# Making q's and k's two parts straight from PSUM, with q's factor in its weights, and taking the row maximum ahead of the reciprocal

## The chip, the cores and the metric
One Trainium2 chip, eight cores. Each core runs the same program on one of the eight images; the weights are shared and each core reads its own copy of them. The time of a run is that of the slowest core, in microseconds (us) on the device. The engines of a core are TensorE (PE in the profile, with PEld for its weight loads), VectorE (DVE), ScalarE (ACT), GpSimd (POOL) and SyncE (SP), which here only issues DMAs.

## The reference
Two attention blocks on x of shape (8, 512, 32, 32), float32, one behind the other. Each is

```
xn   = group_norm(x, 32 groups) * w + b
q,k,v = 1x1 convolutions of xn (+ bias), 8 heads of 64 channels, 1024 positions
attn = softmax(q^T k / 8)                      # per head, 1024 x 1024
h    = attn v, heads side by side
x    = x + 1x1 convolution of h (+ bias)
```

## The kernel before
Float32 accuracy is had from TensorE's faster formats by splitting a number in two: a high part (the value rounded to a narrower format, fp32r) and a low part (the value less its high part). A product is then the sum of three: high x high, high x low, low x high.

Per layer: group norm makes `xn` in two parts. The projections follow: q and k of a head are one 128-row product (64 rows of q, 64 of k), in two halves of 512 positions, so a layer has 16 such pieces, numbered i = 2h + half. Head 0's two and v for all heads are made ahead of the attention loop, the others inside it.

The attention loop runs over g = 0 to 63 (+3), one g for a tile of 128 query rows of a head (8 to a head). An engine does for its iteration g, in a fixed order written out by hand:

- PE: transposes of tile g-3 (line 937), scores of tile g (line 920) into one of two PSUM pairs, a piece of 3 products of a coming q/k half (line 857), and, at g mod 4 = 2, the product of four tiles' probabilities with v (lines 956 to 971; its fp16 products, line 961, read `pair_t`). A q/k half takes four pieces, from g mod 4 = 2 to g mod 4 = 1; it lies in one PSUM bank, `ps_qk`.
- ScalarE: the high part of the transposed tile g-3 twice (`probs_high`, line 537), the exponential of tile g-1 (line 526; tile g too where g mod 4 = 2, so none where it is 3), and in some iterations: `qk_out` (line 482, g mod 4 = 1: bias and factor, PSUM to `qk_full`), `qk_high` (line 493, one iteration later, `qk_full` to `qk_part`), `copy_out`, `out_high` and `weight_high` (line 459, g mod 4 = 0).
- VectorE: `probs_low` twice (line 731), `out_sum` (line 754, g mod 4 = 0), `row_inverse` of tile g-1 (line 725, the reciprocal of the row sum), `row_max` of tile g (line 719), `weight_low` (line 743).
- POOL: `qk_low` (line 402, `qk_full` less its high part), `normalise` (line 375, probabilities times the reciprocal), `split_pair` (lines 387 and 390: two fp16 parts of the tile's first 256 columns), `split_out` (line 415).
- SP: `flip_pair`, a transposing DMA of those two parts to `pair_t` (line 305), `put_qk`, five DMAs that lay a finished q/k half out for the scores (lines 270 and 274), and loads of raw weights (line 280).

Weights come in units of 128x512; each is split by `weight_high` and `weight_low` before use. `SPLIT_AT` says in which iteration: units of q/k at g = 4, 12, 20, 28, 36, 44 and, in layer 0, 52; units of the output projection at 24, 32, 40 and 48. The rest of layer 0's weights and unit 0 of each layer are split on POOL. The factor 1/8 for q is applied in `qk_out`: `qk_scale` holds 1/8 for q's rows and 1 for k's, and `qk_shift` the bias times it.

The semaphores in play: `s_qk` (a half is in PSUM), `s_qkfull`, `s_qkhigh`, `s_qklow`, `s_kput` and `s_qput` (its transfers have landed), `s_plow` (the transposed bank is free), `s_exp`, `s_inv`, `s_norm`. PE waits for `s_qkfull` of the half before it starts the next one (line 855).

Of the kernel before, what the change touches and what calls it, by code (L numbers as in the profile page):

```python
# [79 lines left out]
def attention_blocks(nc, x, weights, small, consts, out):  # L80
    ctx = ExitStack()
    with ctx:
# [15 lines left out]
        qk_full = sb("qk_full", [P, HALF])  # L98
# [70 lines left out]
        s_qkfull = sem("s_qkfull")  # L169
# [69 lines left out]
        def unit_parts(i):  # L239

            kind, at = USES[i]
            return wqk[:, at % 2] if kind == "qk" else wvp[:, at]

# [89 lines left out]
        def _(pool):  # L333
# [36 lines left out]
            for n in range(N):  # L370
# [28 lines left out]
                def qk_low(i):  # L399

                    pool.wait_ge(s_qkhigh, 16 * n + i + 1)
                    nc.gpsimd.tensor_tensor(qk_part[:, 1, :], qk_full[:, :], qk_part[:, 0, :].bitcast(F32),  # L402
                                            ALU.subtract).then_inc(s_qklow, 1)

# [14 lines left out]
                qk_low(0)  # L419
                v_last(0)  # L420
                v_last(1)
                qk_low(1)
                weight_low(n, 0)
                for g in range(G + LAG):
                    if qk_piece(g - 1) and qk_piece(g - 1)[2] == 3 * CT:
                        qk_low(qk_piece(g - 1)[0])
                    if 1 <= g <= G:
                        normalise(g - 1)
                        split_pair(g - 1)
                    if g in SPLIT_OUT_AT:  # L430
                        split_out(SPLIT_OUT_AT[g], s_ptwo, G * n + g)
# [13 lines left out]
        def _(act):  # L445
# [8 lines left out]
            def weight_high(n, i):  # L454


                s = i % RAW
                act.wait_ge(s_raw[s], 16 * (UNITS // RAW * n + raw_ahead[s] + i // RAW + 1))
                nc.scalar.activation(unit_parts(i)[:, 0, :], raw[:, s, :], ACT.Copy).then_inc(s_whigh, 1)
# [15 lines left out]
            for n in range(N):  # L475
                def qk_out(i):

                    act.wait_ge(s_qk, 16 * n + i + 1)
                    if i:

                        act.wait_ge(s_qklow, 16 * n + i)
                    nc.scalar.activation(qk_full[:, :], qk_bank(i), ACT.Identity, bias=qk_shift[:, n, i // 2:i // 2 + 1],  # L482
                                         scale=qk_scale[:, :]).then_inc(s_qkfull, 1)

                def qk_high(i):

                    act.wait_ge(s_qkfull, 16 * n + i + 1)
                    if i:

                        s, k, count = (i - 1) // 2 % 2, (i - 1) % 2, HEADS // 2 * n + (i - 1) // 4 + 1  # L490
                        act.wait_ge(s_kput[s][k], K_PUTS * count)
                        act.wait_ge(s_qput[s][k], Q_PUTS * count)
                    nc.scalar.activation(qk_part[:, 0, :], qk_full[:, :], ACT.Copy).then_inc(s_qkhigh, 1)  # L493
# [67 lines left out]
                qk_out(0)  # L561
                qk_high(0)
                v_one(0)
                qk_out(1)
# [10 lines left out]
                for g in range(G + LAG):  # L575
# [4 lines left out]
                    if qk_piece(g - 1) and qk_piece(g - 1)[2] == 3 * CT:  # L580
                        qk_high(qk_piece(g - 1)[0])
                    if 1 <= g <= G and not exp_early(g - 1):
                        exp(g - 1)
                    if qk_piece(g) and qk_piece(g)[2] == 3 * CT:
                        qk_out(qk_piece(g)[0])
# [21 lines left out]
        def _(dve):  # L607
# [43 lines left out]
            def gn_low(m, ct, *parts):  # L651

                for part in parts or (0, 1):
# [5 lines left out]

            nc.vector.memset(minus_half[:, :], -0.5).then_inc(s_half, 1)  # L660
# [13 lines left out]
            dve.wait_ge(s_whigh, 1)  # L674
            nc.vector.tensor_tensor(unit_parts(FIRST_NEXT)[:, 1, :], raw[:, FIRST_NEXT % RAW, :],
                                    unit_parts(FIRST_NEXT)[:, 0, :].bitcast(F32), ALU.subtract).then_inc(s_wlow, 1)
# [21 lines left out]
            for n in range(N):  # L698
# [37 lines left out]
                def weight_low(i):  # L736

                    dve.wait_ge(s_whigh, units_done(n, i))
                    if i == 1:

                        dve.wait_ge(s_wlow, units_done(n, 0))
                    parts = unit_parts(i)
                    nc.vector.tensor_tensor(parts[:, 1, :], raw[:, i % RAW, :], parts[:, 0, :].bitcast(F32),
                                            ALU.subtract).then_inc(s_wlow, 1)
# [18 lines left out]

                for t in range(KD):
                    v_minus_one(t)
                for t in range(KD, QT):
                    v_low(t)
                for g in range(G + LAG):
                    if g >= LAG:
                        probs_low(g - LAG, 0)  # L770
                        probs_low(g - LAG, 1)
                    if g in SUM_AT:
                        out_sum(SUM_AT[g])
                    if 1 <= g <= G and not exp_early(g - 1):
                        row_inverse(g - 1)
                    if g < G:
                        row_max(g)
                    if exp_early(g):
                        row_inverse(g)
                    if g in SPLIT_AT and (n < N - 1 or SPLIT_AT[g] < FIRST_NEXT):  # L780
                        weight_low(SPLIT_AT[g])
# [40 lines left out]
        def _(pe):  # L822
# [22 lines left out]
            for n in range(N):  # L845
                def project_qk(i, lo, hi):
# [5 lines left out]
                    if lo == 0:  # L852

                        pe.wait_ge(s_qkfull, 16 * n + i)
# [69 lines left out]
                def transpose(g):  # L924

                    pe.wait_ge(s_norm, G * n + g + 1)
                    if g == 0:

                        pe.wait_ge(s_qkfull, 16 * n + 2)
# [47 lines left out]
                def project_out(j, lo, hi):  # L977
# [5 lines left out]
                    if lo == 0:  # L983
                        if j == 0:

                            pe.wait_ge(s_qkfull, 16 * n + 16)
# [152 lines left out]
```

## Time and profile before

| | us |
|---|---|
| median of 3 runs | 546.5 |
| lowest run | 546.2 |
| profiled execution | 544.47 |
| its span (first to last instruction, slowest core) | 542.5 |
| spans of its eight cores | 538.8 to 542.5 |

The profiled execution is of the slowest core. The loop of layer 0 lies from about 46 to 258 us, that of layer 1 from about 309 to 521. The clock granted to TensorE was 0.996 to 1.000 of full speed on all cores. A busy PE is not PE at its peak, since a matmul's end is modelled; starts can be relied on.

### The profile page before, as it was taken

What the parts mean: (1) busy time and instruction counts of PE and PEld (TensorE: products, weight loads), DVE (VectorE), ACT (ScalarE), POOL (GpSimd) and SP (SyncE); (2) the same over time, 40 slices, a digit from 0 to 9 for tenths busy, and PEclk for the clock granted to TensorE, in tenths of its full rate; (3) what the DMA queues carried; (4) which work ended last, traced back from release to release, by engine and by line L of the source; (5) the groups of instructions that cost most, each with busy time, mean ns of one, the idle gap of its engine ahead of it and who ended that gap; (6) DMA issues with size and microseconds to landing.
All of it is one profiled execution on the core that took longest, in us unless ns stands there. A gap on an engine that the chain in (4) does not pass through costs nothing.

```text
span 542.5 us, 8506 instructions; the slowest of 8 cores (538.8 to 542.5 us)
## 1 busy us (share of the span) xinstructions
PE 504.6 (93%) x2656; PEld 374.7 (69%) x2656; DVE 382.7 (71%) x692; ACT 382.5 (70%) x721; POOL 407.8 (75%) x490
## 2 busy tenths in 40 slices
PE   1999899999999999999989989999999999999997
PEld 1777677767666767677668867776766666676675
DVE  3844777777777777886483377777777787778743
ACT  2366788788878888876224587888888878888730
POOL 1654978888888888888353377888888888888830
PEclk9999999999999999999989999999999999999999
DMA  7044747556565765631000747655575565455214
GB/s 235 28 84 131 128 100 123 108 122 126 123 121 114 126 122 119 121 60 39 11 0 14 201 87 118 103 121 100 119 133 103 112 106 100 97 98 97 48 29 148
DMA packets 91292, 55.26 MB, mean 102 GB/s; under 512 B 73072, under 2 KB 73200, under 8 KB 91248
## 3 DMA queue, kind: packets, MB, share of 16 engines
q1 hardware_dynamic: 90816, 54.29, 49.8%
q8 instruction: 22, 0.36, 0.3%
q10 hardware_dynamic: 432, 0.42, 0.3%
q14 instruction: 22, 0.18, 0.1%
HBM read 10.65 MB, written 2.10 MB: 23 GB/s over the span
## 4 chain that ended last, share of the span: by engine, by line
PE 48%; POOL 23%; DVE 13%; ACT 7%; issue 5%; DMA 2%; POOLq 0%; SPq 0%; ACTq 0%
POOL probs L375 8%; PE ps_s L920 8%; PE ps_t L937 8%; PE ps_qk L857 6%; PE ps_s L1010 5%; POOL pair L390 5%; PE ps_pv L956 5%; PE ps_s L868 4%; DVE probs_t_low L731 4%; PE ps_s L896 3%; POOL pair L387 3%; DVE neg_max L719 3%; PE ps_pv L967 3%; ACT probs L526 3%; POOL va L415 3%
## 5 line engine op out<-in xcount | busy, mean ns | idle before, releaser
L526 ACT ACTIVATE probs<-ps_s,neg_max 128x1024 f32<-128x1024 f32 x128 | 143.1, 1118 | 51.5 <-DVE neg_max L719 50.1
L375 POOL TENSOR_SCALAR probs<-probs,row_inv 128x1024 f32<-128x1024 f32 x128 | 144.3, 1127 | 34.6 <-DVE row_inv L725 25.8
L719 DVE TENSOR_REDUCE neg_max<-ps_s 128x1 f32<-128x1024 f32 x128 | 154.5, 1207 | 0.0
L920 PE MATMUL ps_s<-k_lh,q_parts 128*128 128x512 f32 x512 | 149.4, 413 | 4.5 <-issue 4.0
L731 DVE TENSOR_TENSOR probs_t_low<-ps_t,probs_t 128x384 f16<-128x384 f32 x256 | 130.2, 550 | 17.8 <-ACT probs_t L537 15.1
L537 ACT ACTIVATE probs_t<-ps_t 128x384 fp32r<-128x384 f32 x256 | 111.2, 488 | 26.4 <-PE ps_t L937 25.3
L937 PE MATMUL ps_t<-cst,probs 128*128 128x128 f32 x768 | 109.5, 278 | 11.9 <-DVE probs_t_low L731 10.9
L937 PEld LDWEIGHTS ps_t<-cst,probs 128*128 128x128 f32 x768 | 86.2, 140 | 48.1 <-issue 31.9
L920 PEld LDWEIGHTS ps_s<-k_lh,q_parts 128*128 128x128 f32 x512 | 86.9, 189 | 20.0 <-issue 7.1
L857 PE MATMUL ps_qk<-xn,wqk 128*128 128x512 f32 x336 | 95.0, 393 | 0.0
L390 POOL TENSOR_TENSOR pair<-probs,pair 128x256 f16<-128x256 f32 x128 | 86.5, 676 | 10.7
L725 DVE RECIPROCAL row_inv<-row_sum 128x1 f32<-128x1 f32 x128 | 20.9, 163 | 78.6 <-ACT probs L526 78.0
L857 PEld LDWEIGHTS ps_qk<-xn,wqk 128*128 128x128 f32 x336 | 62.9, 188 | 14.7 <-ACT qk_full L482 0.6
L387 POOL TENSOR_SCALAR pair<-probs 128x256 f16<-128x256 f32 x128 | 58.9, 460 | 11.2
L415 POOL TENSOR_TENSOR va<-head_out,va 64x512 fp32r<-64x512 f32 x32 | 40.7, 1273 | 17.5 <-ACT va L557 15.2
L956 PE MATMUL ps_pv<-probs_t,va 128*128 128x512 f32 x192 | 49.1, 391 | 0.0
L402 POOL TENSOR_TENSOR qk_part<-qk_full,qk_part 128x512 fp32r<-128x512 f32 x32 | 40.8, 1276 | 8.1 <-ACT qk_part L493 6.2
L956 PEld LDWEIGHTS ps_pv<-probs_t,va 128*128 128x128 f32 x192 | 35.9, 188 | 8.5 <-issue 0.6
L1010 PE MATMUL ps_s<-va,wvp 128*128 128x512 f32 x150 | 38.3, 401 | 1.3 <-POOL va L415 1.0
L451 ACT ACTIVATE xn<-xin,g_shift,g_scale 128x512 fp32r<-128x512 f32 x16 | 12.2, 807 | 30.6 <-DVE g_shift L648 30.6
L1010 PEld LDWEIGHTS ps_s<-va,wvp 128*128 128x128 f32 x150 | 27.0, 188 | 8.9 <-POOL va L415 1.8
L548 ACT ACTIVATE head_half<-ps_pv,par 64x512 f32<-64x512 f32 x32 | 22.0, 687 | 9.8 <-PE ps_pv L971 9.1
(72 smaller groups left out, 520.8 us busy)
## 6 DMA issues: line engine op xcount, KB each, us to landing
k_lh<-qk_part SPq DMA_DIRECT2D x64, 128.0 KB, 2.3
q_parts<-qk_part SPq DMA_DIRECT2D x32, 256.0 KB, 3.1
q_parts<-qk_part SPq DMA_DIRECT2D x64, 128.0 KB, 3.2
raw<-weights SPq DMA_DIRECT2D x31, 256.0 KB, 2.9
pair_t<-pair SPq DMA_TRANSPOSE x128, 2.5
out<-xin SPq DMA_DIRECT2D x8, 256.0 KB, 2.1
xin<-x SPq DMA_DIRECT2D x3, 512.0 KB, 9.8
xin<-x SPq DMA_DIRECT2D x2, 256.0 KB, 5.5
```

Of the source, the lines that this page charges most:

```text
L375: nc.gpsimd.tensor_scalar(probs[:, s, :], probs[:, s, :], row_inv[:, g % 4:g % 4 + 1], PROB_SCALE, ALU.mult, ALU.mult).then_inc(s_norm, 1)
L387: nc.gpsimd.tensor_scalar(pair[:, s, 0, :], probs[:, s, 0:CD], 1.0, 1.0, ALU.mult, ALU.mult).then_inc(s_pone, 1)
L390: nc.gpsimd.tensor_tensor(pair[:, s, 1, :], probs[:, s, 0:CD], pair[:, s, 0, :], ALU.subtract).then_inc(s_ptwo, 1)
L526: nc.scalar.activation(probs[:, g % LAG, :].rearrange("p (b n) -> p b n", b=2), ps_s[:, b:b + 2, :], ACT.Exp, bias=neg_max[:, g % 4:g % 4 ...
L537: nc.scalar.activation(probs_t[:, KB * b:KB * b + KB, q:q + P], ps_t[:, b, 0:P * KB].rearrange("p (k q) -> p k q", k=KB), ACT.Copy).then_i ...
L719: nc.vector.reduce_max(neg_max[:, g % 4:g % 4 + 1], ps_s[:, b:b + 2, :], AX.XY, negate=True).then_inc(s_max, 1)
L731: nc.vector.tensor_tensor(probs_t_low[:, KB * b:KB * b + KB, q:q + P], ps_t[:, b, 0:P * KB].rearrange("p (k q) -> p k q", k=KB), probs_t[: ...
L857: last = nc.tensor.matmul(ps_qk[:, :], wqk[:, h % 2, w, P * (j % CT):P * (j % CT) + P], xn[:, v, j % CT, HALF * k:HALF * k + HALF], start= ...
L920: last = nc.tensor.matmul(ps_s[:, b + k, :], q_parts[:, w, s, P * qt:P * qt + P], k_lh[:, s, HALF * k:HALF * k + HALF], start=w == 0, stop ...
L937: last = nc.tensor.transpose(ps_t[:, b, P * k:P * k + P], probs[:, g % LAG, P * c:P * c + P], ident)
L956: nc.tensor.matmul(ps_pv[:, :], v_view[:, h, kt, :], probs_t[:, kt, :], start=kt == 0, stop=False)
L1010: mm = nc.tensor.matmul(bank, wvp[:, o, w, P * ct:P * ct + P], a_view[:, ct, v, HALF * k:HALF * k + HALF], start=i in firsts, stop=i in lasts)
```

## The change
- `qk_full` and `qk_out` go. `qk_high` (ScalarE) reads the PSUM bank, adds the bias and writes the high part at once, in the iteration in which `qk_out` stood (g mod 4 = 1). `qk_low` moves from POOL to VectorE, to the head of the iteration g mod 4 = 2: one instruction, PSUM bank plus bias, less the high part. What waited for `s_qkfull` waits for `s_qklow`.
- q's factor goes to its weights. A unit of q/k is now split by two instructions on ScalarE (q's columns with the factor, k's without) and two on VectorE, each of half the size. The split of a layer's unit 0 moves from POOL to VectorE, behind the last `v_low`.
- In VectorE's iteration `row_max(g)` comes ahead of `row_inverse(g-1)`.

```
-    qk_full = sb("qk_full", [P, HALF])
+    def q_or_k(unit, s):
+        return unit.rearrange("p (c s m) -> p c s m", s=2, c=CT)[:, :, s, :]
 # POOL
-    def qk_low(i):
-        pool.wait_ge(s_qkhigh, 16 * n + i + 1)
-        nc.gpsimd.tensor_tensor(qk_part[:, 1, :], qk_full[:, :], qk_part[:, 0, :].bitcast(F32),
-                                ALU.subtract).then_inc(s_qklow, 1)
-    qk_low(0)
-    v_last(0)
-    v_last(1)
-    qk_low(1)
-    weight_low(n, 0)
+    for t in range(KD):
+        v_last(t)
     for g in range(G + LAG):
-        if qk_piece(g - 1) and qk_piece(g - 1)[2] == 3 * CT:
-            qk_low(qk_piece(g - 1)[0])
 # ScalarE
-    nc.scalar.activation(unit_parts(i)[:, 0, :], raw[:, s, :], ACT.Copy).then_inc(s_whigh, 1)
+    high = unit_parts(i)[:, 0, :]
+    if USES[i][0] == "qk":
+        nc.scalar.activation(q_or_k(high, 0), q_or_k(raw[:, s, :], 0), ACT.Copy, scale=SCALE)
+        nc.scalar.activation(q_or_k(high, 1), q_or_k(raw[:, s, :], 1), ACT.Copy).then_inc(s_whigh, 1)
+    else:
+        nc.scalar.activation(high, raw[:, s, :], ACT.Copy).then_inc(s_whigh, 1)
-    def qk_out(i):
...
     def qk_high(i):
-        act.wait_ge(s_qkfull, 16 * n + i + 1)
+        act.wait_ge(s_qk, 16 * n + i + 1)
         if i:
...
-        nc.scalar.activation(qk_part[:, 0, :], qk_full[:, :], ACT.Copy).then_inc(s_qkhigh, 1)
+        nc.scalar.activation(qk_part[:, 0, :], qk_bank(i), ACT.Identity,
+                             bias=qk_shift[:, n, i // 2:i // 2 + 1]).then_inc(s_qkhigh, 1)
     for g in range(G + LAG):
-        if qk_piece(g - 1) and qk_piece(g - 1)[2] == 3 * CT:
-            qk_high(qk_piece(g - 1)[0])
         if 1 <= g <= G and not exp_early(g - 1):
             exp(g - 1)
         if qk_piece(g) and qk_piece(g)[2] == 3 * CT:
-            qk_out(qk_piece(g)[0])
+            qk_high(qk_piece(g)[0])
 # VectorE
+    def weight_low(n, i):
...
+        if USES[i][0] == "qk":
+            nc.vector.scalar_tensor_tensor(q_or_k(low, 0), q_or_k(raw_i, 0), SCALE, q_or_k(high, 0), ALU.mult,
+                                           ALU.subtract)
+            nc.vector.tensor_tensor(q_or_k(low, 1), q_or_k(raw_i, 1), q_or_k(high, 1), ALU.subtract).then_inc(s_wlow, 1)
+        else:
+            nc.vector.tensor_tensor(low, raw_i, high, ALU.subtract).then_inc(s_wlow, 1)
+    def qk_low(i):
+        dve.wait_ge(s_qkhigh, 16 * n + i + 1)
+        nc.vector.scalar_tensor_tensor(qk_part[:, 1, :], qk_bank(i), qk_shift[:, n, i // 2:i // 2 + 1],
+                                       qk_part[:, 0, :].bitcast(F32), ALU.add, ALU.subtract).then_inc(s_qklow, 1)
+    qk_low(0)
     for t in range(KD):
         v_minus_one(t)
-    for t in range(KD, QT):
+    for t in range(KD, 4):
         v_low(t)
+    qk_low(1)
+    for t in range(max(4, KD), QT):
+        v_low(t)
+    weight_low(n, 0)
     for g in range(G + LAG):
+        if qk_piece(g - 1) and qk_piece(g - 1)[2] == 3 * CT:
+            qk_low(qk_piece(g - 1)[0])
         if g >= LAG:
             probs_low(g - LAG, 0)
             probs_low(g - LAG, 1)
         if g in SUM_AT:
             out_sum(SUM_AT[g])
+        if g < G:
+            row_max(g)
         if 1 <= g <= G and not exp_early(g - 1):
             row_inverse(g - 1)
-        if g < G:
-            row_max(g)
         if exp_early(g):
             row_inverse(g)
 # PE, in project_qk, transpose (g == 0) and project_out (j == 0)
-    pe.wait_ge(s_qkfull, ...)
+    pe.wait_ge(s_qklow, ...)
```

## Rows read from the trace of the kernel before

**Rows 1.** The page, part 1: busy us, share of the span, instructions.
```profile
PE 504.6 (93%) x2656; PEld 374.7 (69%) x2656; DVE 382.7 (71%) x692; ACT 382.5 (70%) x721; POOL 407.8 (75%) x490
```

**Rows 2.** Timeline of PE: start us, length us, line, what [idle before <-releaser].
```profile
187.71 0.82 PE L937 MATMUL ps_t<-cst,probs 128*128 128x128 f32 x6
188.28 1.18 PE L920 MATMUL ps_s<-k_lh,q_parts 128*128 128x512 f32 x4
...
191.57 0.85 PE L857 MATMUL ps_qk<-xn,wqk 128*128 128x512 f32 x3
192.92 0.92 PE L937 MATMUL ps_t<-cst,probs 128*128 128x128 f32 x6 [0.49 <-DVE probs_t_low L731]
...
194.61 0.85 PE L857 MATMUL ps_qk<-xn,wqk 128*128 128x512 f32 x3
...
196.68 0.61 PE L961 MATMUL ps_pv<-pair_t,v_two 128*128 128x512 f16 x2
...
200.74 0.82 PE L937 MATMUL ps_t<-cst,probs 128*128 128x128 f32 x6
201.75 1.16 PE L920 MATMUL ps_s<-k_lh,q_parts 128*128 128x512 f32 x4 [0.19 <-issue]
```

**Rows 3.** Timeline of all engines, same stretch: DVE, ScalarE (ACT) and POOL.
```profile
188.76 1.02 DVE L731 TENSOR_TENSOR probs_t_low<-ps_t,probs_t 128x384 f16<-128x384 f32 x2
...
189.70 0.67 DVE L754 SCALAR_TENSOR_TENSOR head_out<-ps_pv,head_half 64x512 f32<-64x512 f32 x1
...
190.38 0.16 DVE L725 RECIPROCAL row_inv<-row_sum 128x1 f32<-128x1 f32 x1
...
190.46 1.21 DVE L719 TENSOR_REDUCE neg_max<-ps_s 128x1 f32<-128x1024 f32 x1
...
190.64 1.13 POOL L375 TENSOR_SCALAR probs<-probs,row_inv 128x1024 f32<-128x1024 f32 x1
190.94 0.62 ACT L459 ACTIVATE wqk<-raw 128x512 fp32r<-128x512 f32 x1
...
191.59 0.71 DVE L743 TENSOR_TENSOR wqk<-raw,wqk 128x512 fp32r<-128x512 f32 x1
...
192.23 1.01 DVE L731 TENSOR_TENSOR probs_t_low<-ps_t,probs_t 128x384 f16<-128x384 f32 x2
192.65 0.68 POOL L390 TENSOR_TENSOR pair<-probs,pair 128x256 f16<-128x256 f32 x1
...
193.29 0.78 ACT L482 ACTIVATE qk_full<-ps_qk,qk_shift,qk_scale 128x512 f32<-128x512 f32 x1
...
197.51 1.27 POOL L402 TENSOR_TENSOR qk_part<-qk_full,qk_part 128x512 fp32r<-128x512 f32 x1
```

**Rows 4.** The source line of the transposing DMA: issue to landing.
```profile
DMA to landing us min/median/max: 2.4/2.5/5.0
```

**Rows 5.** Groups of DVE: count, busy us, mean ns, idle before.
```profile
L761 DVE SCALAR_TENSOR_TENSOR xin<-ps_s,par,xin 128x512 f32<-128x512 f32 x14 | 10.2, 745 | 18.2 <-PE ps_s L1010 18.2
L712 DVE TENSOR_TENSOR va<-ps_s,va 128x512 fp32r<-128x512 f32 x12 | 8.3, 692 | 14.9 <-ACT va L512 14.9
```

**Rows 6.** Timeline at 59 us; then source lines, ns min/median/max.
```profile
59.37 1.13 POOL L375 TENSOR_SCALAR probs<-probs,row_inv 128x1024 f32<-128x1024 f32 x1
...
59.94 1.09 DVE L743 TENSOR_TENSOR wqk<-raw,wqk 128x512 fp32r<-128x512 f32 x1
...
L387 POOL TENSOR_SCALAR pair<-probs x128: 404/406/803, 51.9 to 519.2; 128x256 f16<-128x256 f32 x128
...
L731 DVE TENSOR_TENSOR probs_t_low<-ps_t,probs_t x256: 539/549/559, 54.5 to 521.7; 128x384 f16<-128x384 f32 x128
...
L743 DVE TENSOR_TENSOR wqk<-raw,wqk x13: 691/721/1360, 59.9 to 454.6; 128x512 fp32r<-128x512 f32 x13
```

**Rows 7.** Timeline where layer 0's loop begins: PE and DVE.
```profile
46.86 2.20 PE L857 MATMUL ps_qk<-xn,wqk 128*128 128x512 f32 x9
47.27 0.69 DVE L712 TENSOR_TENSOR va<-ps_s,va 128x512 fp32r<-128x512 f32 x1 [2.03 <-ACT va L512]
```

More of the change, by code:

```diff
@@ L168, in attention_blocks @@
         s_qk = sem("s_qk")
-        s_qkfull = sem("s_qkfull")
         s_qkhigh = sem("s_qkhigh")
@@ L475, in _, with qk_high @@
             for n in range(N):
-                def qk_out(i):
+                def qk_high(i):
                     act.wait_ge(s_qk, 16 * n + i + 1)
[L479 to L485, printed above, removed]
-                    act.wait_ge(s_qkfull, 16 * n + i + 1)
                     if i:
@@ L558, in out_high @@
                                          ACT.Copy).then_inc(s_ohigh, 1)
-                qk_out(0)
                 qk_high(0)
                 v_one(0)
-                qk_out(1)
                 v_one(1)
@@ L658, in gn_low @@
                                             ALU.subtract).then_inc(s_xlow, 1)
+            def weight_low(n, i):
+                dve.wait_ge(s_whigh, units_done(n, i))
+                if i == 0:
+                    dve.wait_ge(s_wlow, units_done(n - 1, UNITS - 1))
+                raw_i, high, low = raw[:, i % RAW, :], unit_parts(i)[:, 0, :].bitcast(F32), unit_parts(i)[:, 1, :]
+                if USES[i][0] == "qk":
[4 more added lines that the diff above has]
+                    nc.vector.tensor_tensor(low, raw_i, high, ALU.subtract).then_inc(s_wlow, 1)
             nc.vector.memset(minus_half[:, :], -0.5).then_inc(s_half, 1)
@@ L672, in _ @@
             gn_stats(0, 1)
-            dve.wait_ge(s_whigh, 1)
-            nc.vector.tensor_tensor(unit_parts(FIRST_NEXT)[:, 1, :], raw[:, FIRST_NEXT % RAW, :],
-                                    unit_parts(FIRST_NEXT)[:, 0, :].bitcast(F32), ALU.subtract).then_inc(s_wlow, 1)
+            weight_low(-1, FIRST_NEXT)
             gn_low(0, 0, 0)
@@ L734, in probs_low @@
                                             ALU.subtract).then_inc(s_plow, 1)
[L736 to L744, printed above, removed]
+                def qk_low(i):
+                    dve.wait_ge(s_qkhigh, 16 * n + i + 1)
+                    nc.vector.scalar_tensor_tensor(qk_part[:, 1, :], qk_bank(i), qk_shift[:, n, i // 2:i // 2 + 1],
+                                                   qk_part[:, 0, :].bitcast(F32), ALU.add, ALU.subtract).then_inc(s_qklow, 1)
                 def out_sum(k):
@@ L780, in _ @@
                     if g in SPLIT_AT and (n < N - 1 or SPLIT_AT[g] < FIRST_NEXT):
-                        weight_low(SPLIT_AT[g])
+                        weight_low(n, SPLIT_AT[g])
                     if g == PARTIAL_AT:
@@ L852, in project_qk @@
                     if lo == 0:
-                        pe.wait_ge(s_qkfull, 16 * n + i)
+                        pe.wait_ge(s_qklow, 16 * n + i)
                     for j in range(lo, hi):
@@ L927, in transpose @@
                     if g == 0:
-                        pe.wait_ge(s_qkfull, 16 * n + 2)
+                        pe.wait_ge(s_qklow, 16 * n + 2)
                         pe.wait_ge(s_coef, CT * (n + 1))
@@ L984, in project_out @@
                         if j == 0:
-                            pe.wait_ge(s_qkfull, 16 * n + 16)
+                            pe.wait_ge(s_qklow, 16 * n + 16)
                         if j == 1:
```

## The prediction

> **What bounds the kernel now.** I read the page's busy shares first: PE is busy for 93% of the span, the others for 70 to 75% [rows 1], so PE time and the holes in it are what a change can move. The totals don't say where the holes are. PE's own timeline does, in the attention loop, where the work repeats every four row tiles. I call the four iterations 0, 1, 2, 3 (g mod 4), T0 the start of the transposes (line 937) of iteration 0, and count in us from T0. In the period shown, T0 is 187.71, and the next is 200.74: 13.03 [rows 2]. PE goes without a stop from T2 (192.92, +5.21) to the next T0 (7.82), and has one hole, 0.66 ahead of T2 (line 857 starts at 191.57, its three products take 0.69; the transposes come at 192.92, released by DVE line 731) [rows 2]. Without it a period is 12.37. A second, smaller hole is the scores of a head's first tile: 201.75, 1.01 behind their T0 where 0.57 is usual, 0.44 late [rows 2], because k's last half is still on its way: POOL's line 402, which makes its low part, ran as late as 197.51 [rows 3].
>
> The other engines' timelines of the same stretch show what makes the first hole: DVE's queue has no gap. Probs_low 188.76, out_sum 189.70, row_inverse 190.38, row_max 190.46, weight_low 191.59, probs_low 192.23 [rows 3]; its first half is done 0.55 later, and T2 comes at 192.92. So T0 to T2 = 1.05 (PE to ScalarE to DVE) + the DVE string 3.47 + 0.69 = 5.21. This is the loop that sets the period: T0, DVE's string, T2, then 7.82 of PE work to the next T0.
>
> Two more paths lie close under it, and the change touches both. (a) The first q/k product of iteration 2 (194.61, T0+6.90, T2+1.69) waits for its PSUM bank. ScalarE's line 482 frees it at 193.29+0.78 = T0+6.36: slack 0.54 less 0.05 of signal [rows 2, 3]. (b) The fp16 products, line 961, at 196.68 (T0+8.97) need the transposed pair of iteration 3's tile: row_inverse 190.38, POOL 190.64, its last step 192.65 done at 193.33, then 2.5 for the transfer [rows 3, 4] = 195.83. Slack 0.85.
>
> **The change part by part.**
>
> 1. *Low part of q, k from POOL to DVE, read from PSUM; bank held until it is done.* 32 instructions of 1.27 leave POOL (197.51's row [rows 3]); POOL gets no faster where it counts, since path (b) is set by when row_inverse lets it start. ScalarE loses 32 of its two passes (0.78 the first, the second unneeded); it has idle time anyway. DVE gains 32 instructions that the trace doesn't have. Bounds: 0.69 (line 712, same shape, one PSUM input) and 0.75 (line 761, the same operation with a pointer scalar) [rows 5]; I take 0.69 to completion, 0.62 of queue. It costs by its place, ahead of iteration 2's probs_low. DVE then does: D = start of probs_low of iteration 1 (T0+4.52 now); row_max at D+0.94 (spacing 188.76 to 189.70); 1.13 later (190.46 to 191.59) row_inverse; 0.08 later qk_low, at D+2.15; done D+2.84 [rows 3]. PE may start Q2 at D+2.89. ScalarE's part is ready: it runs behind exp, at T0+5.58 to 6.36. Now Q2 starts at T0+6.90 = D+2.38. So path (a) becomes the bound: PE waits 0.5 more in every period that makes q and k, and all of its queue behind it (the rest of the head's sum, T3) with it. On DVE itself probs_low waits behind qk_low, about 0.6, which the time up to T3 covers.
>
> 2. *Row maximum ahead of the reciprocal.* Between the same neighbours, the string from T0 to D is as long as before: nothing gained at the hole. In iteration 1 and 2 DVE no longer waits for exp, which is idle time of an engine that has it to spare. But the reciprocal of iteration 3's tile moves from T0+2.67 to T0+3.80 (one row_max, 1.13). Path (b) goes with it: POOL starts at T0+4.06 instead of 2.93, the pair is ready 2.4 to 2.7 later (190.64 to 193.33 is 2.69, in which line 387 was stretched; see 3), lands after 2.5: T0+8.95 to 9.25 [rows 3, 4]. With path (a)'s delay line 961 is at T0+9.5, so (b) stays just hidden there, but binds where there is no Q2.
>
> 3. *q's factor in the weights: two instructions for one on ScalarE and DVE, in six periods of a layer.* From the spacings, 0.06 to 0.12 longer. The larger question is a collision that the trace shows at this very line: DVE's line 743 (both inputs in SBUF) started at 59.94, while POOL's line 375 ran from 59.37 to 60.50, and ended 0.53 after that, 1.09 long instead of 0.69 [rows 6]; over the run it goes up to 1.36, and POOL's line 387 from 0.41 to 0.80, when weight_low came first, while line 731, with an input in PSUM, keeps 0.54 to 0.56 whatever POOL does [rows 6]. Now the reciprocal and weight_low start together: POOL's 1.13 us multiplication would begin at T0+4.06, weight_low at about T0+3.95 (ScalarE's half begins at 190.94, T0+3.23, and takes 0.62 [rows 3]). If DVE is first, POOL is held 0.5 and (b) reaches T0+9.45: no loss. If POOL is first, or gets in between the two halves, D moves by 1.0. I take it that the single instruction (four periods with an output weight) escapes and the pair is caught half the time.
>
> The Trainium skill (SBUF — State Buffer, section on the two separate sides) says that whichever of DVE with two SBUF inputs and GpSimd starts first holds the shared port for the whole instruction. By that rule the trace agrees, and it would make either order a full block: with every weight_low caught the result is the third case below. The same page's rule leaves the new qk_low free of it, as one input lies in PSUM.
>
> 4. *weight_low of a layer's first unit from POOL to DVE, behind the last v_low.* PE's first q/k products at 46.86 wait for it. DVE's last v_low is at 47.27 [rows 7]; 0.62 and then 0.75 for the two halves give 48.65: PE idles 1.8 there. The exp chain behind is latency bound and absorbs some (row_max of tile 0 is only 0.7 later); bounds 0.7 and 2; I take 1.3 per layer.
>
> 5. *The late k half.* qk_low is done at T0+7.4 instead of about 11 (197.51+1.27, less 187.71). Its five transfers on SP's queue stand behind the transposing transfer of iteration 0's tile, and can start about 1 us earlier than now; that transfer itself goes later by the reciprocal's 1.1. The 0.44 at each head start goes. Behind it DVE's string is next, so where a weight_low follows, nothing is won.
>
> **Sum.** A period with q/k weights: T0 to D 4.52+0.1, to Q2 2.89, Q2 to the next T0 6.13 (194.61 to 200.74 [rows 2]): 13.64, +0.6; caught by the collision 14.6, +1.6; mean +1.1, six per layer: 6.6. With an output weight: the same less 0.1 (one of the two holes goes): +0.5, four per layer: 2.0. Without weights (two): D at T0+3.9, but line 961 waits for (b) at T0+9.1; period 9.1+4.06 = 13.15 against 12.37+0.4: +0.4, 0.8. The last three, without q/k products: line 961 could go at 8.97-0.69 = 8.28, (b) gives 9.1 to 9.4: +0.8 each, 2.4. Start 1.3. Together 13 per layer, 26 in all. The profiled execution took 544.5 (span 542.5, 2.0 around it); it becomes 570.5. The median before is 546.5, 2.0 above it, so the forecast is 572.
>
> **Rivals.**
> - *No collision*: 6x0.6 instead of 6x1.1, so 10 per layer; 566. For it: DVE is ahead by 0.1 in my count. Against: the pair leaves a gap in the middle, and such stretches are in the trace now.
> - *POOL first nearly always*: ten periods of +1.5, 20 per layer; 586. Decides if ScalarE's half of the weight ends later than T0+4.0.
> - *The waits stay hidden*: if DVE's string has slack that I don't see (qk_low in the time in which DVE waited for exp), Q2 is late by 0.1 to 0.2 only, the head-start holes close, and the start costs 1: 2 to 4 us, 549. Against it: DVE's starts are back to back from 188.76 to 192.23.
> - *Faster, the other side*: POOL's queue, 1.27 shorter per period, and ScalarE's, 0.6 shorter, free the loop, and both holes (0.66 and half of 0.44) close: 11 periods x 0.8 x 2 = 18 less, 528. It decides if T2 waits in truth for ScalarE or POOL, not for DVE's queue. The releaser in the row of 192.92 is DVE line 731, and DVE's string is not shortened by anything here.
> - *The change doesn't do what it says* (the factor or the split compiled to something else): no sign; inside the rest.
>
> **How the numbers follow.** Forecast 0.40, no collision 0.27, POOL first 0.18, hidden 0.11, faster 0.04. The range 555 to 590 takes in the first three with their bounds (qk_low at 0.75 adds 0.06 x 14 x 2 = 2; the start 0.7 to 2 is 1 us either way per layer; path (b) 0.3 a period). 2%, 11 us, is about what a measurement tells from no change: slower than 557.4 holds the first three except a small part: 0.84; within 2% 0.12; faster 0.04.
>
> **What the new profile would show.** PE's first q/k product of iteration 2 (line 857's group) with a wait of some 0.5, released by DVE's new PSUM subtraction, 14 times a layer; the hole ahead of T2 still there, 0.7 or more, and larger where POOL's multiplication is beside weight_low, whose halves then last over 0.5; POOL's wait for row_inverse larger; no late scores at head starts; a hole of 1.8 ahead of the first q/k products of a layer; DVE's wait for exp ahead of its reciprocals much smaller; periods of 13.6 to 14.6. Wrong I would be if DVE's string from T0 to D got shorter than 4.5, or if PE's wait for qk_low isn't there.

## The result, and the profile after

The changed kernel takes 575.95 us in the median, against 546.2: a ratio of 1.0552 (95% interval 1.0535 to 1.0569; the two medians alone give 1.0544), 30 us slower. Forecast were 572 and a range of 555 to 590. The profiled execution has a span of 573.7 on its slowest core (before: 542.5). Times and ratios here and below leave out executions in which cores of one half of the chip had a lower granted clock (the 546.5 of the table further up counts one); of e1 and f1, where half were such, I give the remaining times and no ratio.

The changed kernel's page, part 1 (busy us, share of the span, instructions) and part 4 (the chain that ended last, by engine):

```profile
PE 508.4 (89%) x2656; PEld 373.9 (65%) x2656; DVE 407.7 (71%) x742; ACT 367.6 (64%) x705; POOL 364.5 (64%) x456
...
POOL 41%; PE 23%; issue 22%; DVE 9%; DMA 2%; ACT 2%; POOLq 0%; SPq 0%
```

PE has the same work (2656 instructions) and 89% in place of 93% [rows 1]: its busy time is 3.8 longer, and the other 27 of the 31 us are holes. Part 5 of the two pages, PE's transposes and q/k products with the idle time ahead of them, before (lines 937, 857) and changed (938, 858), tells where:

```profile
L937 PE MATMUL ps_t<-cst,probs 128*128 128x128 f32 x768 | 109.5, 278 | 11.9 <-DVE probs_t_low L731 10.9
L857 PE MATMUL ps_qk<-xn,wqk 128*128 128x512 f32 x336 | 95.0, 393 | 0.0
...
L938 PE MATMUL ps_t<-cst,probs 128*128 128x128 f32 x768 | 108.8, 277 | 30.6 <-DVE probs_t_low L729 18.3
L858 PE MATMUL ps_qk<-xn,wqk 128*128 128x512 f32 x336 | 97.3, 399 | 10.7 <-DVE qk_part L737 7.4
```

The holes ahead of the transposes have grown by 18.7 us, and those ahead of the q/k products, of which there were none, are 10.7. The engines that lost work, POOL and ScalarE, are idler, and yet POOL is now 41% of the chain that ended last. That is no contradiction: it has fewer instructions, but those that are left start later, and others wait for them.

The list of waits of the changed kernel (engine, line, who was waited for: us in total, times, longest):

```profile
POOL probs L377 <- DVE row_inv L723: 114.2, 45, 16.1
...
DVE row_inv L723 <- ACT probs L515: 38.1, 30, 1.5
...
PE ps_qk L858 <- DVE qk_part L737: 7.2, 14, 0.7
...
PE ps_pv L962 <- DMA pair_t<-pair: 4.6, 5, 2.3
```

VectorE waits 38 us for the exponential ahead of its reciprocals, half of the 78 before; this is what the swap was able to give. POOL waits 114 us for the reciprocals. PE has a wait for the new low part of q and k that wasn't there, and one for the pair's transfer. The longest of the latter, 2.3, is a single place in layer 1 (g = 54): the transfer landed 4.1 behind its issue instead of 2.4 to 2.5, and behind the hole, from 515 to 518, the granted clock was 0.50 (1.2 GHz). That period takes 16.43, where five of the eight cores need 13.2. Three cores have such a hole, the two slowest among them; the forecast has no term for it.

The period whose like was shown of before, [rows 2, 3] (g = 44 to 47, a unit of q/k weights in its iteration 0). Timeline of the changed kernel: start us, length us, engine, line. Line 938 is the transposes, 858 the q/k products; on DVE 729 is probs_low, 748 out_sum, 717 row_max, 723 row_inverse, 654 and 656 the two halves of weight_low, 737 qk_low; 377 is POOL's multiplication.

```profile
199.07 0.82 PE L938 MATMUL ps_t<-cst,probs 128*128 128x128 f32 x6
...
200.13 1.02 DVE L729 TENSOR_TENSOR probs_t_low<-ps_t,probs_t 128x384 f16<-128x384 f32 x2
...
201.07 0.67 DVE L748 SCALAR_TENSOR_TENSOR head_out<-ps_pv,head_half 64x512 f32<-64x512 f32 x1
...
201.66 1.21 DVE L717 TENSOR_REDUCE neg_max<-ps_s 128x1 f32<-128x1024 f32 x1
...
202.80 0.14 DVE L723 RECIPROCAL row_inv<-row_sum 128x1 f32<-128x1 f32 x1
...
203.04 1.36 POOL L377 TENSOR_SCALAR probs<-probs,row_inv 128x1024 f32<-128x1024 f32 x1 [2.04 <-DVE row_inv L723]
203.05 0.44 DVE L654 SCALAR_TENSOR_TENSOR wqk<-raw,wqk 128x256 fp32r<-128x256 f32 x1
203.42 1.25 DVE L656 TENSOR_TENSOR wqk<-raw,wqk 128x256 fp32r<-128x256 f32 x1
...
204.59 1.01 DVE L729 TENSOR_TENSOR probs_t_low<-ps_t,probs_t 128x384 f16<-128x384 f32 x2
...
205.28 0.92 PE L938 MATMUL ps_t<-cst,probs 128*128 128x128 f32 x6 [1.49 <-DVE probs_t_low L729]
...
206.65 0.15 DVE L723 RECIPROCAL row_inv<-row_sum 128x1 f32<-128x1 f32 x1
206.72 0.73 DVE L737 SCALAR_TENSOR_TENSOR qk_part<-ps_qk,qk_shift,qk_part 128x512 fp32r<-128x512 f32 x1
...
207.60 0.94 PE L858 MATMUL ps_qk<-xn,wqk 128*128 128x512 f32 x3 [0.47 <-DVE qk_part L737]
...
213.83 0.81 PE L938 MATMUL ps_t<-cst,probs 128*128 128x128 f32 x6
```

T0 is 199.07 and the next one 213.83: 14.76 against 13.03. Read it from T0 on. Probs_low, out_sum and row_max follow one another as before, the reciprocal comes last, at T0+3.73. POOL starts at T0+3.97 and is at once beside weight_low: the first half (203.05) passes, POOL goes ahead behind it, and the second half (203.42) lasts 1.25 where it needs 0.41. So probs_low starts at T0+5.52, T2 is at T0+6.21 (5.21 before), then row_max, reciprocal and qk_low follow, qk_low ends at 207.45, and PE's first q/k product is at 207.60, T0+8.53: it was 6.90.

A period with an output weight, whose weight_low is one instruction. Its T0 is 185.44, the next one 199.07: 13.63.

```profile
189.16 0.14 DVE L723 RECIPROCAL row_inv<-row_sum 128x1 f32<-128x1 f32 x1
...
189.33 0.69 DVE L658 TENSOR_TENSOR wvp<-raw,wvp 128x512 fp32r<-128x512 f32 x1
189.41 1.60 POOL L377 TENSOR_SCALAR probs<-probs,row_inv 128x1024 f32<-128x1024 f32 x1 [2.21 <-DVE row_inv L723]
...
191.06 0.87 PE L938 MATMUL ps_t<-cst,probs 128*128 128x128 f32 x6 [0.90 <-POOL probs L377]
...
192.86 0.96 PE L858 MATMUL ps_qk<-xn,wqk 128*128 128x512 f32 x3
```

Here weight_low (189.33, 0.69) keeps its length and POOL's multiplication is held for it: 1.60 instead of 1.13. T2 waits for POOL and is at T0+5.62; the same period of before (g = 40) had it at 5.40. The first q/k product starts at T0+7.42, 0.06 behind the end of qk_low (192.07 and 0.73 long), so it is the bank that sets the end here too. But it is only 0.11 later behind T2 than before (1.80, it was 1.69), since T2 is late itself.

Source lines of the changed kernel, ns min/median/max: the halves of weight_low and POOL's multiplication.

```profile
L654 DVE SCALAR_TENSOR_TENSOR wqk<-raw,wqk x16: 415/440/564, 12.3 to 479.5; 128x256 fp32r<-128x256 f32 x16
...
L656 DVE TENSOR_TENSOR wqk<-raw,wqk x16: 411/1251/1254, 12.6 to 479.8; 128x256 fp32r<-128x256 f32 x16
...
L377 POOL TENSOR_SCALAR probs<-probs,row_inv x128: 1112/1122/1603, 54.4 to 549.3; 128x1024 f32<-128x1024 f32 x128
```

Of the sixteen second halves the median is 1251, the least 411: thirteen lie in the loops, and by their rows eleven of these, all from g = 12 on, are caught, not half of them. The other two are those of g = 4, where POOL starts 0.38 behind the first half: there the halves last 0.56 and 0.41, and POOL is held (1.43). POOL's 1603 is the other order, with the single instruction.

The beginning of layer 0's loop, to be laid beside [rows 7]:

```profile
48.30 0.69 DVE L710 TENSOR_TENSOR va<-ps_s,va 128x512 fp32r<-128x512 f32 x1 [2.03 <-ACT va L501]
48.91 0.41 DVE L654 SCALAR_TENSOR_TENSOR wqk<-raw,wqk 128x256 fp32r<-128x256 f32 x1
49.24 0.42 DVE L656 TENSOR_TENSOR wqk<-raw,wqk 128x256 fp32r<-128x256 f32 x1
...
49.71 1.66 PE L858 MATMUL ps_qk<-xn,wqk 128*128 128x512 f32 x6 [1.66 <-DVE wqk L656]
```

PE's first q/k products wait 1.66 for weight_low's second half behind the last v_low, and the same in layer 1.

### The profile page after: what moved, and what is told of

Same layout as the page of the kernel before. It is cut to its first block, busy times and chain, and to the rows that moved or that the text cites. A ratio compares the mean times of both kernels' runs of the same rounds, so it can differ in the third digit from the quotient of the medians.

```text
span 573.7 us, 8476 instructions; the slowest of 8 cores (568.9 to 573.7 us)
## 1 busy us (share of the span) xinstructions
PE 508.4 (89%) x2656; PEld 373.9 (65%) x2656; DVE 407.7 (71%) x742; ACT 367.6 (64%) x705; POOL 364.5 (64%) x456
## 4 chain that ended last, share of the span: by engine, by line
POOL 41%; PE 23%; issue 22%; DVE 9%; DMA 2%; ACT 2%; POOLq 0%; SPq 0%
POOL probs L377 20%; POOL pair L392 11%; POOL pair L389 7%; PE ps_s L1011 5%; PE ps_s L897 4%; PE ps_t L938 3%; DVE neg_max L717 2%; DVE probs_t_low L729 2%; POOL va L411 2%; PE ps_qk L858 2%; PE ps_s L869 2%; PE ps_s L921 2%; PE ps_pv L957 2%; DMA xin<-x 2%; PE ps_pv L968 1%
## 5 line engine op out<-in xcount | busy, mean ns | idle before, releaser
L377 POOL TENSOR_SCALAR probs<-probs,row_inv 128x1024 f32<-128x1024 f32 x128 | 150.6, 1176 | 121.7 <-DVE row_inv L723 113.8
L858 PE MATMUL ps_qk<-xn,wqk 128*128 128x512 f32 x336 | 97.3, 399 | 10.7 <-DVE qk_part L737 7.4
L392 POOL TENSOR_TENSOR pair<-probs,pair 128x256 f16<-128x256 f32 x128 | 86.3, 675 | 10.7
L858 PEld LDWEIGHTS ps_qk<-xn,wqk 128*128 128x128 f32 x336 | 60.9, 188 | 33.5 <-issue 10.9
L389 POOL TENSOR_SCALAR pair<-probs 128x256 f16<-128x256 f32 x128 | 52.2, 407 | 11.2
L723 DVE RECIPROCAL row_inv<-row_sum 128x1 f32<-128x1 f32 x128 | 19.6, 153 | 38.2 <-ACT probs L515 38.2
L968 PE MATMUL ps_pv<-probs_t_low,v_short 128*64 128x512 f16 x192 | 27.5, 395 | 0.0
```

The costliest lines, as they stand in the source:

```text
L377: nc.gpsimd.tensor_scalar(probs[:, s, :], probs[:, s, :], row_inv[:, g % 4:g % 4 + 1], PROB_SCALE, ALU.mult, ALU.mult).then_inc(s_norm, 1)
L389: nc.gpsimd.tensor_scalar(pair[:, s, 0, :], probs[:, s, 0:CD], 1.0, 1.0, ALU.mult, ALU.mult).then_inc(s_pone, 1)
L392: nc.gpsimd.tensor_tensor(pair[:, s, 1, :], probs[:, s, 0:CD], pair[:, s, 0, :], ALU.subtract).then_inc(s_ptwo, 1)
L858: last = nc.tensor.matmul(ps_qk[:, :], wqk[:, h % 2, w, P * (j % CT):P * (j % CT) + P], xn[:, v, j % CT, HALF * k:HALF * k + HALF], start= ...
```

## The experiments

Twelve kernels ran. Percentages are the ratio to the kernel before, measured beside it on the same chip; us are medians. Code is cut to the lines that matter.

**e1, reciprocal first again** (all else as changed; in each of VectorE's iterations):

```
-                    if g < G:
-                        row_max(g)
                     if 1 <= g <= G and not exp_early(g - 1):
                         row_inverse(g - 1)
+                    if g < G:
+                        row_max(g)
```

> The changed kernel with the reciprocal ahead of the row maximum again, all else as changed. Theory (the swap moves the reciprocal of iteration 3's tile behind a row maximum, so that POOL's multiplication starts beside weight_low and is in the way of its second half): the multiplication starts about 1.1 us earlier, periods with q/k weights go from 14.7 to about 13.9, those with output weights stay or get 0.3 longer as qk_low now waits behind the row maximum and the exponential; some 10 us less in all, 566. Rival 1 (the two-piece weight split costs by itself, wherever POOL is): no more than 3 us less, 573 or more. Rival 2 (only the wait for the PSUM bank counts): the same or slower, 576 to 580.

Measured: 569.4 and 569.5, 6.5 below the changed kernel. The collision is milder, as its source line for the second half shows:

```profile
L656 DVE TENSOR_TENSOR wqk<-raw,wqk x16: 418/617/619, 14.5 to 479.4; 128x256 fp32r<-128x256 f32 x16
```

The median is 617 ns instead of 1251. The gain is less than the 10 expected: with the reciprocal first, VectorE waits for the exponential ahead of qk_low, and PE's waits for the bank grow from 7.2 us in 14 to 16.1 us in 26. So the swap had two sides, one of which paid.

**e2, one instruction per weight unit** (the root of 1/8 on q's and k's weights and on both biases; the scores are the same):

```
-  nc.vector.scalar_tensor_tensor(q_or_k(low, 0), q_or_k(raw_i, 0), SCALE, q_or_k(high, 0), ALU.mult, ALU.subtract)
-  nc.vector.tensor_tensor(q_or_k(low, 1), q_or_k(raw_i, 1), q_or_k(high, 1), ALU.subtract).then_inc(s_wlow, 1)
+  nc.vector.scalar_tensor_tensor(low, raw_i, SCALE ** 0.5, high, ALU.mult, ALU.subtract).then_inc(s_wlow, 1)
```

(On ScalarE, too, one instruction takes the place of two.)

> The changed kernel with one factor, the root of 1/8, on both q's and k's weights and biases, so that a unit is split by one instruction on ScalarE and one on VectorE; order of maximum and reciprocal as changed. Theory (POOL gets in between the two halves of weight_low, which alone makes the periods with q/k weights 14.7 and not 13.6 as those with output weights): 13 such periods lose about 1.0 each, 562 to 564. Rival (POOL's multiplication would come first or hold the single instruction too): 574 to 577.

Measured: 564.66, +3.48% (3.25 to 3.71). As expected by the theory, 11 less than the changed kernel. The periods with q/k weights from g = 12 on take 13.7 to 14.0 instead of 14.7 to 15.0, and the others stay as long as in the changed kernel, but for a few tenths. In its timeline VectorE's single instruction comes first by 0.08 and POOL is the one that is held, as it is with every weight unit from g = 12 on:

```profile
198.33 0.69 DVE L651 SCALAR_TENSOR_TENSOR wqk<-raw,wqk 128x512 fp32r<-128x512 f32 x1
198.41 1.59 POOL L377 TENSOR_SCALAR probs<-probs,row_inv 128x1024 f32<-128x1024 f32 x1 [2.04 <-DVE row_inv L719]
```

The single instruction has two inputs in SBUF just as each half had; only the gap between the two is gone.

**e3, both undone.**

> Both: reciprocal first again and one factor for q's and k's weights. Theory: once either of the two is undone the collision is gone, so the second brings little: 563 to 566, what is left above before being PE's wait for qk_low and the start of each layer. Rival (the two costs are separate and add): 550 to 555.

Measured: 567.42, +3.94% (3.67 to 4.21). No sum of two gains: it is even 2.8 above e2. Once weight_low is one instruction, row maximum first is the better order of the two in the changed kernel. The periods that make q and k are 0.3 to 0.6 longer than e2's (those with q/k weights 14.09 in the mean, e2 13.79), as the bank wait hangs on this order; only the last three of a layer are shorter.

**e4, unit 0's weight_low ahead of the last v_low.**

```
-                for t in range(max(4, KD), QT):
+                for t in range(max(4, KD), QT - 1):
                     v_low(t)
                 weight_low(n, 0)
+                v_low(QT - 1)
```

> The changed kernel with weight_low of a layer's unit 0 ahead of the last v_low on VectorE instead of behind it. Theory (PE's hole of 1.7 ahead of the first q/k products of each layer is made by this place): the hole goes, 1 to 1.8 us per layer are won, 572.5 to 574. Rival (the loop's first exponentials are the limit there, the hole is cover): no change, 575 to 576.

Measured: 572.6, +4.88% (4.60 to 5.15): 3.4 less than changed, 1.7 per layer, as much as the hole. In the traces (median of the cores) the first T0 of a layer (g = 4) lies 9.56 behind the start of its last v product, in both layers, against 11.52 in the changed kernel and 9.85 before.

**b1, the kernel before with the swap alone.**

> The kernel before with only the swap: row maximum ahead of the reciprocal. Theory: the string of VectorE up to iteration 1's probs_low is as long as before, but POOL's multiplication of iteration 3's tile starts 1.1 later, and with POOL's queue as full as before (the low part of q and k still there) the transfer of the pair and the transposes of iteration 2 come late: 0.3 to 0.6 more a period, 555 to 562. Rival (VectorE's wait for the exponential was the cost): 535 to 543.

Measured: 560.7, +2.86% (2.56 to 3.15). The swap by itself costs 15 to 16 us, with q and k made as before. Its timeline at a unit of q/k weights (line 743 weight_low, 375 POOL's multiplication, 937 the transposes of iteration 2):

```profile
170.06 0.15 DVE L725 RECIPROCAL row_inv<-row_sum 128x1 f32<-128x1 f32 x1
...
170.25 0.69 DVE L743 TENSOR_TENSOR wqk<-raw,wqk 128x512 fp32r<-128x512 f32 x1
170.32 1.61 POOL L375 TENSOR_SCALAR probs<-probs,row_inv 128x1024 f32<-128x1024 f32 x1 [0.81 <-DVE row_inv L725]
...
171.98 0.87 PE L937 MATMUL ps_t<-cst,probs 128*128 128x128 f32 x6 [1.17 <-POOL probs L375]
```

The reciprocal is late, POOL is held by weight_low, and PE waits 1.17 for POOL.

**e6, the low part of q and k alone** (of the change only this is left; the weights' factor is e2's, unit 0 as in e4, the order as before):

> The changed kernel with three of its parts undone: reciprocal first again, one factor for q's and k's weights, unit 0 split ahead of the last v_low. What is left of the change is the low part of q and k on VectorE, straight from PSUM, with the bank held until it is done. Theory (PE's wait for qk_low alone makes most of what is left above the kernel before): 562 to 565, some 18 us over before, in the 24 periods with q/k products 0.7 each. Rival (the wait replaces another one, and the rest is the start): 550 to 555.

Measured: 563.45, +3.29% (3.00 to 3.58), 17.9. The wait, in its list of waits:

```profile
PE ps_qk L855 <- DVE qk_part L733: 18.8, 26, 0.8
```

26 times 0.7: 18.8 us, about the whole difference. This is the cost with the reciprocal first, where VectorE waits for the exponential ahead of qk_low; in the changed kernel's order the wait is shorter. With b1's 15, the pair's 11 (e2) and the start's 3 (e4) this would be some 47, and the change costs 30: the late reciprocal and the late qk_low overlap in the changed kernel and are not two parts of a sum.

**e5, q and k ahead of the exponential and the row maximum:**

```
 # ScalarE, iteration 1
+                    if qk_piece(g) and qk_piece(g)[2] == 3 * CT:
+                        qk_high(qk_piece(g)[0])
                     if 1 <= g <= G and not exp_early(g - 1):
                         exp(g - 1)
-                    if qk_piece(g) and qk_piece(g)[2] == 3 * CT:
-                        qk_high(qk_piece(g)[0])
```

and on VectorE qk_low behind the same iteration's probs_low.

> The changed kernel with ScalarE's high part of q and k ahead of the exponential in iteration 1, and VectorE's low part right behind that iteration's probs_low, ahead of the row maximum, instead of at the head of iteration 2. Theory (PE waits 0.5 us in each q/k period for qk_low, which stands behind a row maximum and a reciprocal): that wait goes, periods with output weights shrink from 13.6 by 0.3 to 0.5, where the transfer of the pair is next; the collision stays, so periods with q/k weights go from 14.7 to about 14.2; 565 to 569 in all. Rival (the exponential and with it POOL are put off as much as PE gains): 575 to 578.

Measured: 585.1, +7.29% (7.03 to 7.55). Neither: 9 us worse than changed. I had overlooked who waits for that exponential. In its timeline (line 481 qk_high, 515 the exponential, 921 the scores of iteration 2):

```profile
194.39 0.69 ACT L481 ACTIVATE qk_part<-ps_qk,qk_shift 128x512 fp32r<-128x512 f32 x1 [1.32 <-DMA q_parts<-qk_part]
...
194.97 1.11 ACT L515 ACTIVATE probs<-ps_s,neg_max 128x1024 f32<-128x1024 f32 x1
...
196.22 1.20 PE L921 MATMUL ps_s<-k_lh,q_parts 128*128 128x512 f32 x4 [1.26 <-ACT probs L515]
```

PE's scores need the PSUM pair that the exponential of two tiles before has read. ScalarE's qk_high waits for the transfers of the half before and then goes first, the exponential is put off, and PE stands for 1.26 in front of the scores; over the whole run such waits are 16.6 us, in 17 places.

**b2, the kernel before with the weights split one iteration earlier** (`SPLIT_AT = {g - 1: i for g, i in SPLIT_AT.items()}`).

> The kernel before with each weight unit split one iteration earlier, in iteration 3 instead of 0, where VectorE does not set the pace. Theory (the hole of 0.66 ahead of the transposes of iteration 2 is VectorE's string, of which weight_low is 0.64): the hole closes in the 21 periods with weights, 10 to 13 us less, 534 to 537. Rival (ScalarE or POOL is as late there): 544 to 547.

Measured: 556.62, +2.02% (1.73 to 2.32). Wrong in sign, and by the same collision. Its timeline (376 POOL's multiplication, 744 weight_low, 732 probs_low, 938 the transposes, here of iteration 1; T0 is 165.49):

```profile
166.16 1.13 POOL L376 TENSOR_SCALAR probs<-probs,row_inv 128x1024 f32<-128x1024 f32 x1
166.37 1.45 DVE L744 TENSOR_TENSOR wqk<-raw,wqk 128x512 fp32r<-128x512 f32 x1
...
167.75 1.01 DVE L732 TENSOR_TENSOR probs_t_low<-ps_t,probs_t 128x384 f16<-128x384 f32 x2
...
168.43 0.92 PE L938 MATMUL ps_t<-cst,probs 128*128 128x128 f32 x6 [0.51 <-DVE probs_t_low L732]
```

Weight_low is moved to where the multiplication of iteration 2's tile runs, 166.16 to 167.29. It lasts 1.45 instead of 0.69, its median over the whole run, and a hole opens one iteration sooner, ahead of iteration 1's transposes. The one ahead of T2 gets smaller (0.17 to 0.42) but does not close.

**f1, five places at once** (e1's order, e2, e4, e5 and b2's earlier split in one kernel).

> The changed kernel with its five places mended: reciprocal first again, one factor for q and k, weights split in iteration 3, unit 0 ahead of the last v_low, q's and k's parts made ahead of the exponential and the row maximum. Theory: no wait for qk_low, no collision, no weight_low in the string; periods of 12.6 to 12.9, 527 to 535. Rival (VectorE's 0.7 more per period has to be paid somewhere): 545 to 550.

Measured: 563.7 and 564.7. It holds e5's fault, so it tells little but that this fault is enough: its PE waits 25 us for that exponential ahead of scores.

**f4, reciprocal first in iteration 0 only** (with e2's single instruction):

```
+                    if g % 4 == 0 and 1 <= g <= G:
+                        row_inverse(g - 1)
                     if g < G:
                         row_max(g)
-                    if 1 <= g <= G and not exp_early(g - 1):
+                    if g % 4 and 1 <= g <= G and not exp_early(g - 1):
                         row_inverse(g - 1)
```

> The changed kernel with one factor for q and k, and with the reciprocal first in iteration 0 only (there POOL and the pair's transfer hang on it), the row maximum first in iterations 1, 2 and 3 (there VectorE would wait for the exponential ahead of qk_low). Theory: periods 13.65 as with one factor alone where q and k are made, since there PE's wait for qk_low sets the end; the others and the last three of a layer get 0.2 to 0.8 shorter; 558 to 562. Rival (the place of the reciprocal matters in every period): 550 to 555.

Measured: 560.41, +2.64% (2.35 to 2.93), 4.3 below e2. As expected, the periods with weights that make q and k stay at 13.6 to 14.0, but for the first of a layer (14.4).

**f6, and on PE the product with v ahead of the next half's first q/k products:**

```
+                    if g >= 6 and g % 4 == 2:
+                        probs_v((g - 6) // 4)
                     if qk_piece(g):
                         project_qk(*qk_piece(g))
```

> The kernel of the run above with one move on PE: in iteration 2 the product with v comes ahead of the next q/k half's first products, so that qk_low has 3.1 us more. Theory (PE's wait for qk_low is the end of the loop in each period): it goes, VectorE's string up to iteration 1's probs_low is next, as in the kernel before; periods 13.1 to 13.2, 546 to 551. Rival (qk_low's time on VectorE has to be paid, wherever PE waits): no change against the run above.

Measured: 550.1, +0.79% (0.57 to 1.01): 10.3 less for one move on PE. Its list of waits: the bank is waited for only at the two starts, and what is left is the old hole ahead of T2.

```profile
PE ps_t L936 <- DVE probs_t_low L725: 12.5, 20, 1.1
...
PE ps_qk L856 <- DVE qk_part L733: 1.3, 2, 0.7
```

**f5, and the weights' low parts on POOL, a period earlier.**

> As the run above, and the weights' low parts inside the loop go to POOL, one period earlier (POOL has the time that the low part of q and k took): for q and k two instructions, the raw weights times the factor and the difference. Theory (VectorE's string is 3.9 instead of 4.6 without weight_low, and PE's own work of 12.4 is next): periods 12.4 to 12.7, unit 0 in time, 527 to 535. Rival (POOL's 1.3 to 1.9 us per weight unit delay its multiplication, and PE's transposes wait for it): 540 to 548.

Measured: 546.8, +0.29% (0.06 to 0.53). Better than f6, but not 527 to 535. It lies in the rival's range (540 to 548), though not for the rival's reason. Its timeline (DVE 730 row_inverse, 724 row_max, 736 probs_low; ACT 555 out_high, 465 weight_high, 535 probs_high; PE 944 the transposes, T0 at 188.77):

```profile
191.43 0.17 DVE L730 RECIPROCAL row_inv<-row_sum 128x1 f32<-128x1 f32 x1
191.47 0.63 ACT L555 ACTIVATE va<-head_out 64x512 fp32r<-64x512 f32 x1
191.51 1.21 DVE L724 TENSOR_REDUCE neg_max<-ps_s 128x1 f32<-128x1024 f32 x1
...
192.00 0.62 ACT L465 ACTIVATE wvp<-raw 128x512 fp32r<-128x512 f32 x1
...
192.53 0.84 ACT L535 ACTIVATE probs_t<-ps_t 128x384 fp32r<-128x384 f32 x2
...
193.02 1.02 DVE L736 TENSOR_TENSOR probs_t_low<-ps_t,probs_t 128x384 f16<-128x384 f32 x2 [0.30 <-ACT probs_t L535]
...
193.73 0.92 PE L944 MATMUL ps_t<-cst,probs 128*128 128x128 f32 x6 [0.24 <-DVE probs_t_low L736]
```

VectorE has no weight_low there and still its probs_low starts only at T0+4.25, after 0.3 of waiting: it waited for ScalarE, whose out_high and weight_high stand ahead of probs_high. T2 is at T0+4.96 instead of 5.21, and a period that I compared (175.73 to 188.77) is 13.04. ScalarE's string (T0+4.25 here) is just 0.3 shorter than VectorE's (T0+4.52 in [rows 3]), so 0.3 is what taking weight_low out of VectorE's was able to give. Taking weight_high out of that place as well was not tried, so whether a kernel with q and k straight from PSUM can beat the one before stays open.

## Why the prediction was right, and where it was not

- *What bounds the kernel* (VectorE's string from T0 to iteration 1's probs_low, then 7.82 of PE): right. Where nothing collides, the string and what hangs on it have the lengths that were worked out from before's rows.
- *Part 1, qk_low at its place* (path a, 0.5 in every period that makes q and k): the place is right. From probs_low of iteration 1 to the first q/k product 2.89 was worked out, and the rows above give 2.92 (189.94 to 192.86) and 3.01 (204.59 to 207.60). e6 keeps of the change only qk_low and is 3.3% slower, and f6 takes the wait away by giving PE something else to do. But a wait of 0.5 was to be seen 14 times a layer, and the list has 14 in both layers together, 0.47 in the rows above: with an output weight T2 is late by itself, and the wait behind it is hidden but for 0.11. The duration was taken at 0.69; it is 0.73.
- *Part 2, the reciprocal one row maximum later* (from T0+2.67 to 3.80; path b just hidden where q/k products follow): the place is right, 3.73. But I had said that beyond the last periods it costs nothing by itself. b1 shows +2.9% in a kernel in which the q/k wait isn't the bound: POOL's multiplication is late for T2 itself. In the changed kernel, too, T2 waits for POOL with an output weight (0.2 to 0.4 later than before), which the forecast didn't have; there path (a) covers it, as it is as late.
- *Part 3, the split of the weights*: the mis-sized term. I took periods with q/k weights at +1.1, a mean of 0.6 (missed) and 1.6 (caught), and the pair is caught in every one from g = 12 on: from T0 to T0 14.7 to 15.0 in layer 0, mean 14.84 against 13.13, +1.71. With an output weight 13.83 against 13.35 in the mean, +0.48, forecast 0.5; without weights 13.13 against 12.75, +0.38, forecast 0.4. The sixth, g = 4, is not caught and no longer than before (13.68, it was 13.85). So the six come to 5 x 1.71 less 0.17, 8.4 a layer, where 6.6 stood: 1.8 a layer, 3.6 in all. With the start's 0.4 a layer (part 4) this is about what the forecast is short of. The last three periods of layer 0 were +0.8 each as forecast (0.82, 0.78, 0.82). That 572 came near 576 is in part luck: no period took the mean, it lies between two cases of which one came in nearly every time, and the term's own case (caught: +1.6) is what was measured. e2 shows the cause: with two instructions made one, on ScalarE and on VectorE, 11 us go, 10 of them in these ten periods.
- *Part 4*, 1.3 per layer at the start: 1.7, by e4 and by the traces (T0 of g = 4 is 11.52 behind the last v product, it was 9.85).
- *Part 5*, the late k half goes: it did at the other head starts of layer 0 (scores 0.57 to 0.58 behind T0). But at g = 56 PE stood 1.23 in front of them (0.62 before). The period ahead of it makes no q/k products in iterations 2 and 3 and is over 1 us shorter (13.57), while the transfers come no sooner: k's last one lands at 243.24, T0+15.53 of that period, where the like one at g = 44 is at T0+15.04. In layer 1 this core has no such wait; its T0 there is late already (the period of 16.43).
- *The rivals.* Hidden falls with e6, faster with b1 (the swap) and e6 (POOL's and ScalarE's shorter queues), both slower than the kernel before. "No collision" is e2, 564.66, where 566 had been worked out. "POOL first nearly always" (586) needed the single instruction to be caught too, which it is not.

The collision can be told from the trace alone: POOL's multiplication goes from 1.12 to 1.60 beside a weight_low of 0.69 that came first, and a second half goes from 0.41 to 1.25. The Trainium skill (SBUF — State Buffer, section on the two separate sides) says that the first of the two engines to start has the shared port for the whole instruction; by that rule the trace agrees in both orders, as long as weight_low is a single instruction (VectorE ahead by 0.08 at 189.33, POOL ahead by 0.21 in b2). With the pair the recorded starts don't tell who has it: at 203.04 POOL's row starts 0.01 ahead of the first half, which keeps its 0.44, and at g = 4 it starts 0.11 ahead of the second, which keeps its 0.41.

## What to carry to other kernels

Before moving work off a crowded engine, list what the moved instruction will stand behind in the new queue and who waits for its end: here 41 us of POOL's work went to a place where 0.73 each of VectorE cost PE 0.5 to 0.7 a period. A swap inside one queue that removes a wait is free only if nobody waits for the instruction that was put back. And one instruction with two SBUF inputs isn't the same as two halves, when POOL has an instruction waiting (e2, 11 us): keep it whole, or keep it away from the neighbour.

## What the runs showed of the hardware

- Between two back-to-back VectorE instructions with both inputs in SBUF, POOL gets in: the first half lasts 0.44, POOL's 1.12 instruction goes ahead, the second half lasts 1.25 instead of 0.41. With a single instruction of 0.69 POOL waits instead (1.60). It came out this way in all eleven periods with q/k weights from g = 12 on, with POOL's recorded start 0.01 to 0.02 ahead of the first half's, and the other way in the two of g = 4, where POOL starts 0.38 behind it: 0.56 and 0.41, and 1.43 for POOL.
- Half-size instructions: 0.40 to 0.42 each on ScalarE for 128x256 (0.62 for 128x512), 0.41 to 0.44 on VectorE (0.69).
- VectorE's subtraction straight from PSUM with a per-row bias, 128x512, takes 0.72 to 0.75, and isn't stretched by POOL in any of 32.
